# The second attention and feed-forward of a two-layer kernel as one pipeline over pairs of tiles

**Profile.** The page is one execution under the profiler, slowest core; times in us unless marked ns, Lnnn a source line. Parts: engine busy times, 40 slices in busy tenths (PEclk is TensorE's granted clock), DMA queues, the critical chain, the costliest instruction groups (busy, mean ns, idle before and its releaser), DMA issues.

```text
span 352.3 us, 8257 instructions
## 1 busy us (share of the span) xinstructions
PE 264.8 (75%) x2762; PEld 223.2 (63%) x2762; DVE 259.0 (74%) x684; ACT 174.1 (49%) x383; POOL 179.5 (51%) x234
## 2 busy tenths in 40 slices
PE   5688578887787969959999999723754576587954
PEld 4587455665566948839999987422533355487854
DVE  5899769999998387524666755665766766999992
ACT  3668466666662051225666644403322236568761
POOL 2545727898875017187776705476755345430000
PEclk9989969999999566978999999955555559999998
DMA  7115300103101100012443451111110000000001
GB/s 250 52 32 197 159 2 4 60 3 87 31 0 33 32 1 0 0 32 67 107 106 96 98 72 40 37 30 40 45 30 22 16 2 0 2 1 31 17 31 45
DMA packets 14145, 16.78 MB, mean 48 GB/s; under 512 B 2288, under 2 KB 11504, under 8 KB 13984
## 3 DMA queue, kind: packets, MB, share of 16 engines
q1 hardware_dynamic: 11840, 11.72, 10.7%
q0 software_dynamic: 2272, 4.66, 6.1%
HBM read 11.72 MB, written 4.65 MB: 46 GB/s over the span
## 4 chain that ended last, share of the span: by engine, by line
DVE 39%; PE 22%; issue 19%; POOL 12%; DMA 4%; ACT 2%; DVEq 0%; SPq 0%; POOLq 0%; ACTq 0%
POOL arena_f L1766 5%; DVE arena_f L1232 5%; DVE xn L1164 4%; POOL arena_f L1774 4%; DVE rowmax L1222 4%; DVE arena_f L1608 3%; DMA arena_f<-xn_rows,ids 3%; DVE arena_f L1627 2%; PE ps L455 2%; DVE moments L1148 2%; POOL rstd L1676 2%; PE ps L578 2%; DVE arena_f L1598 2%; PE ps L442 2%; DVE xT_lo L1169 2%
## 5 line engine op out<-in xcount | busy, mean ns | idle before, releaser
L1766 POOL DMA_INDIRECT arena_f<-xn_rows,ids x39 | 37.1, 950 | 13.4 <-issue 13.4
L1774 POOL DMA_INDIRECT arena_f<-y_rows,slot_u x32 | 31.7, 992 | 20.1 <-DMA y_rows<-arena_f 11.4
L1676 POOL TENSOR_TENSOR rstd<-veps,minus_half 128x2 f32<-128x2 f32 x32 | 22.9, 715 | 29.9 <-DVE veps L1157 26.9
L1169 DVE TENSOR_TENSOR xT_lo<-ps,xT_hi 128x128 fp32r<-128x128 f32 (+1 forms) x63 | 21.5, 342 | 15.4 <-ACT xT_hi L974 7.1
L336 PE MATMUL ps<-xT_hi,w_hi 128*128 128x256 f32 x48 | 15.9, 332 | 13.1 <-issue 7.5
L1164 DVE TENSOR_SCALAR xn<-x,mv,rstd 128x128 f32<-128x128 f32 x32 | 16.1, 571 | 11.2 <-POOL rstd L1676 10.9
L629 PE MATMUL ps<-down_x,arena_f 128*128 x156 | 23.9, 275 | 0.1
L1427 DVE TENSOR_TENSOR arena_f<-arena_f,ps 128x176 f32<-128x176 f32 x39 | 13.2, 338 | 13.5 <-ACT arena_f L980 10.1
L909 ACT ACTIVATE arena_f<-arena_f 128x1024 f32<-128x1024 f32 x16 | 16.9, 1057 | 12.1 <-DVE arena_f L1232 12.1
L904 ACT COPY arena_f<-ps 128x512 f32<-128x512 f32 x32 | 17.4, 589 | 10.4 <-PE ps L455 10.4
L1222 DVE TENSOR_REDUCE rowmax<-ps 128x8 f32<-128x512 f32 x32 | 20.5, 682 | 1.4 <-PE ps L442 1.4
(11 more groups left out here) (204 smaller groups left out, 925.1 us busy)
## 6 DMA issues: line engine op xcount, KB each, us to landing
y_rows<-arena_f SPq DMA_DIRECT2D x39, 64.0 KB
arena_f<-in_moe SPq DMA_DIRECT2D x4, 496.0 KB, 3.9
down_x<-in_down SPq DMA_DIRECT2D x1, 1408.0 KB, 7.9
arena_f<-in_ctx SPq DMA_DIRECT2D x8, 128.0 KB, 2.3
xn_rows<-xn_all SPq DMA_DIRECT2D x4, 256.0 KB, 3.3
out<-x SPq DMA_DIRECT2D x8, 128.0 KB, 1.9
x<-in_x SPq DMA_DIRECT2D x1, 768.0 KB, 6.2
arena_f<-xn_rows,ids POOLq DMA_INDIRECT x39
```

Of the source, the lines that this page charges most:

```text
L1169: return dve.tensor_tensor(out, src, high.bitcast(F32), ALU.subtract).then_inc(S[done], 1)
L1676: pool.tensor_tensor(rstd[:, cols], veps[:, cols], minus_half[:], ALU.pow).then_inc(S[f"rstd{norm}"], 1)
L1766: pool.indirect_dma_start(xg[:, b % 4], None, xn_d, bass.IndirectOffsetOnAxis(ap=ids[:, b:b + 1], axis=0)).then_inc(S[f"xg_in{b % 4}"], 16)
L1774: pool.indirect_dma_start(y_g[:, j], None, y_d, bass.IndirectOffsetOnAxis(ap=slot_u[:, j:j + 1], axis=0)).then_inc(S[f"yg_in{g % 2}"], 16)
```

**Starting point.**

| | before |
|---|---|
| median of three runs | 352.67 us |
| the profiled execution, its own time | 354.3 us |
| its span in the profile | 352.3 us |
| mean granted TensorE clock | 0.855 |
| busy, share of the span: TensorE / VectorE / ScalarE / GpSimd | 75% / 74% / 49% / 51% |

**Task.**

```python
# x: 32 x 64 x 128, that is 2048 tokens of 128 features (16 tiles of 128 tokens, 8 pairs of tiles)
x = x + L0_xattn(_layernorm(x), ctx, ctx, Wq, Wk, Wv, Wo)        # 16 heads
x = x + L0_ffn(_layernorm(x), ...)                               # 8 experts, the best 2 of each token, and a shared one
x = x + L1_xattn(_layernorm(x), ctx, Wq, bq, Wk, bk, Wv, bv)     # one head, 64 queries by 64 keys
x = x + L1_ffn(_layernorm(x), w1, b1, w2, b2)                    # 128 -> 512 -> 128

def _layernorm(x, eps=1e-05):
    m = jnp.mean(x, axis=-1, keepdims=True)
    v = jnp.var(x, axis=-1, keepdims=True)
    return (x - m) / jnp.sqrt(v + eps)

def _L1_xattn_ref(input_seq, condition_seq, Wq, bq, Wk, bk, Wv, bv):
    q = jnp.einsum('bsd,ed->bse', input_seq, Wq) + bq
    k = jnp.einsum('btd,ed->bte', condition_seq, Wk) + bk
    v = jnp.einsum('btd,ed->bte', condition_seq, Wv) + bv
    attn = jax.nn.softmax(jnp.einsum('bse,bte->bst', q, k), axis=-1)
    return jnp.einsum('bst,bte->bse', attn, v)

def _L1_ffn_ref(x, w1, b1, w2, b2):
    h = float2fix(jnp.einsum('bsd,df->bsf', x, w1) + b1, 8)     # rounded to multiples of 1/256
    h = pwlin_gelu_basic(h, 8, 8)        # GELU, linear between 33 breakpoints on [-4, 4]
    h = float2fix(h, 8)
    return float2fix(jnp.einsum('bsf,fd->bsd', h, w2) + b2, 8)
```

**Modification.** The second attention and the second feed-forward become one loop of rounds over the eight pairs. In round `r` pair `r` is in attention (`a`), pair `r - 1` in the first half of the feed-forward (`up`), pair `r - 2` in GELU and the second half (`down`), and pair `r - 3` is added to `x`. Both normalisations move to ScalarE (`x * rstd + shift`), `shift = -mean * rstd` is worked out on GpSimd; ScalarE makes a small activation that loads the table of Exp and one that loads the table of GELU in each round. The PSUM banks are single where they were double by parity. The extra matmuls go. `combine(0)` moves ahead of the last shared chunks.

```diff
@@ tensor
-            def keep_warm(n, bank):
-                for _ in range(n):
-                    pe.matmul(ps[:, bank, 0:PW], w_hi[:, 0:P], w_hi[:, 0:PW], start=True, stop=True)
...
             def ff_up(k):
-                if k >= 2:
-                    pe.wait_ge(S["n_ready"], k - 1)
+                if k >= 1:
+                    pe.wait_ge(S["n_ready"], k)
...
             def ff_down(k):
                 pe.wait_ge(S["yq_ready"], k + 1)
-                if k >= 2:
-                    pe.wait_ge(S["oq_ready"], k - 1)
+                if k >= 1:
+                    pe.wait_ge(S["oq_ready"], k)
...
-            for k in range(NITEM + 1):
-                if k + 3 < NITEM:
-                    ff_turn(k + 3)
-                if k + 2 < NITEM:
-                    ff_up(k + 2)
-                if k < NITEM:
-                    keep_warm(WARM_FF, 6)
-                if k >= 1:
-                    ff_down(k - 1)
+            q1_turn(0)
+            for r in range(NPAIR + 2):
+                a, up, down = r, r - 1, r - 2
+                if inside(a, NPAIR):
+                    q1_proj(a)
+                    scores1(a)
+                if inside(up, NPAIR):
+                    ff_turn(up)
+                if inside(a, NPAIR):
+                    p1_turn(a)
+                if inside(up, NPAIR):
+                    ff_up(up)
+                if inside(a, NPAIR):
+                    values1(a)
+                if inside(a + 1, NPAIR):
+                    q1_turn(a + 1)
+                if inside(down, NPAIR):
+                    ff_down(down)
@@ scalar
+            def normal(g, norm, to, ready):
+                act.wait_ge(S[f"rstd{norm}"], g + 1)
+                act.wait_ge(S[f"shift{norm}"], 2 * g + 2)
+                for i in range(2):
+                    t = 2 * g + i
+                    n = act.activation(to[:, i, :], x[:, t, :], ACT.Identity, scale=rstd[:, one(t)],
+                                       bias=shift[:, one(t)])
+                n.then_inc(S[ready], 1)
+            def load_table(f):
+                act.activation(spare[:, 0:1], quarter[0:1], f)
+            keep_y(NQ - 1)
+            load_table(ACT.Exp)
+            q1_normal(0)
+            for r in range(NPAIR + 3):
+                a, up, down = r, r - 1, r - 2
+                if inside(a, NPAIR):
+                    q1_high(a)
+                if inside(r - 3, NPAIR):
+                    ff_oq(r - 3)
+                if inside(down, NPAIR):
+                    ff_gelu(down)
+                if inside(a, NPAIR):
+                    q1_keep(a)
+                    if r >= 2:
+                        load_table(ACT.Exp)
+                if inside(up, NPAIR):
+                    ff_normal(up)
+                    ff_high(up)
+                if inside(a, NPAIR):
+                    exps1(a)
+                    keep_p1T(a)
+                    if r >= 1:
+                        load_table(ACT.Gelu)
+                if inside(a + 1, NPAIR):
+                    q1_normal(a + 1)
+                if inside(up, NPAIR):
+                    ff_n(up)
+                if inside(down, NPAIR):
+                    ff_yq(down)
@@ vector
+            add_shared(2)
+            for r in range(NPAIR + 3):
+                a, up, down = r, r - 1, r - 2
+                if inside(a, NPAIR):
+                    q1_low(a)
+                if r == 0:
+                    add_shared(3)
+                if inside(r - 3, NPAIR):
+                    ff_add(r - 3)
+                if inside(a + 1, NPAIR):
+                    combine(a + 1)
+                if inside(down, NPAIR):
+                    ff_diff(down)
+                if inside(a, NPAIR):
+                    diffs1(a)
+                if inside(down, NPAIR):
+                    ff_rise(down)
+                if inside(up, NPAIR):
+                    ff_low(up)
+                if inside(down, NPAIR):
+                    ff_y(down)
+                if inside(a, NPAIR):
+                    sums1(a)
+                    add_v(a)
+                if inside(up, NPAIR):
+                    ff_knots(up)
@@ gpsimd
             def rstds(g, norm):
...
+                if norm >= 2:
+                    pool.tensor_scalar(shift[:, cols], mv[:, cols, 0], -1.0, 1.0, ALU.mult,
+                                       ALU.mult).then_inc(S[f"shift{norm}"], 1)
+                    hold(pool, f"rstd{norm}", g + 1)
+                    hold(pool, f"shift{norm}", 2 * g + 1)
+                    pool.tensor_tensor(shift[:, cols], shift[:, cols], rstd[:, cols],
+                                       ALU.mult).then_inc(S[f"shift{norm}"], 1)
...
+            for g in range(NPAIR):
+                if g + 1 < NPAIR:
+                    rstds(g + 1, 2)
+                if g + 3 < NPAIR:
+                    gather_rows(g + 3)
+                rstds(g, 3)
```

More of the change, by code:

```diff
@@ L292, in two_layers @@
         quarter = sb("quarter", [P, 1])
+        fT_hi_, fT_lo_ = carve(arena_r, [2 * PW, 2 * PW])
+        fT_hi = fT_hi_.rearrange("p (s n) -> p s n", s=2)
+        fT_lo = fT_lo_.rearrange("p (s n) -> p s n", s=2)
+        shift = sb("shift", [P, NT])
+        spare = sb("spare", [1, 2])
         ident = const[:, C_ID:C_ID + P]
@@ L702, in _, with q1_turn, q1_proj, scores1 @@
                     up(n)
-            def q1_turn(g, s):
+            def q1_turn(g):
                 pe.wait_ge(S["axn_ready"], g + 1)
-                if after(g, 1):
+                if g >= 1:
                     pe.wait_ge(S["axT_lo"], g)
+                    pe.wait_ge(S["apT_kept"], g)
                 for i in range(2):
-                    mm = pe.transpose(ps[:, 0, i * P:(i + 1) * P], xn[:, s, i, :], ident)
+                    mm = pe.transpose(ps[:, 0, i * P:(i + 1) * P], xn[:, g % 2, i, :], ident)
                 mm.then_inc(S["axT_done"], 1)
-            def q1_proj(g, s):
+            def q1_proj(g):
                 pe.wait_ge(S["axT_hi"], g + 1)
                 pe.wait_ge(S["axT_lo"], g + 1)
-                if after(g, 1):
+                if g >= 1:
                     pe.wait_ge(S["aq_kept"], g)
-                split3(pe, ps[:, 7, 0:PW], W_Q1, xT_hi[:, s], xT_lo[:, s]).then_inc(S["aq_done"], 1)
-            def scores1(g, s):
+                else:
+                    pe.wait_ge(S["sh_added"], 2)
+                split3(pe, ps[:, 7, 0:PW], W_Q1, xT_hi[:, g % 2], xT_lo[:, g % 2]).then_inc(S["aq_done"], 1)
+            def scores1(g):
                 pe.wait_ge(S["aq_kept"], g + 1)
-                if after(g, 2):
-                    pe.wait_ge(S["adiff"], g - 1)
+                if g >= 1:
+                    pe.wait_ge(S["adiff"], g)
                 for i in range(2):
@@ L767, in _ @@
-            pe.wait_ge(S["silu_done"], NCH)
-            pe.wait_ge(S["prod_done"], NCH)
[L769 to L779, removed]
             def ff_turn(k):
-                t, nt = ITEMS[k]
-                pe.wait_ge(S["fxn_ready"], t // 2 + 1)
+                pe.wait_ge(S["fxn_ready"], k + 1)
@@ L788, in ff_turn @@
                     pe.wait_ge(S["fxT_lo"], k)
-                for i in range(nt):
-                    mm = pe.transpose(ps[:, 7, i * P:(i + 1) * P], xn[:, t // 2 % 2, t % 2 + i, :], ident)
+                else:
+                    pe.wait_ge(S["sh_added"], 3)
+                for i in range(2):
+                    mm = pe.transpose(ps[:, 4, i * P:(i + 1) * P], xn_all[:, 2 * k + i, :], ident)
                 mm.then_inc(S["fxT_done"], 1)
             def ff_up(k):
-                n = ITEMS[k][1] * P
@@ L804, in ff_up @@
                 mm.then_inc(S["up_done"], 1)
             def ff_down(k):
-                nt = ITEMS[k][1]
-                n = nt * P
                 pe.wait_ge(S["yq_ready"], k + 1)
-                if k >= 2:
-                    pe.wait_ge(S["oq_ready"], k - 1)
-                for i in range(nt):
-                    o = ps[:, 4 + k % 2, i * P:(i + 1) * P]
+                if k >= 1:
+                    pe.wait_ge(S["oq_ready"], k)
+                else:
+                    pe.wait_ge(S["sh_added"], NQ)
@@ L814, in ff_down @@
+                for i in range(2):
+                    o = ps[:, 1, i * P:(i + 1) * P]
                     pe.matmul(o, ones_r[:, 0:P], bias_r[:, B_DOWN:B_DOWN + P], start=True, stop=False)
                     for c in range(FC):
-                        mm = pe.matmul(o, yq[:, k % 2, c * n + i * P:c * n + (i + 1) * P],
+                        mm = pe.matmul(o, yq[:, k % 2, c * PW + i * P:c * PW + (i + 1) * P],
                                        wff[:, F_DOWN + c * P:F_DOWN + (c + 1) * P], start=False, stop=(c == FC - 1))
@@ L818, in ff_down @@
                 mm.then_inc(S["fd_done"], 1)
-            pe.wait_ge(S["axT_lo"], NPAIR)
-            pe.wait_ge(S["aq_kept"], NPAIR)
+            pe.wait_ge(S["silu_done"], NCH)
+            pe.wait_ge(S["prod_done"], NCH)
+            y_back(3)
             pe.wait_ge(S["bias_ready"], 2)
```

(147 more changed lines are left out.)

120 lines of the change are left out of this document (40 added, 80 removed).

**Estimate beforehand.** A serial loop through fixed engine orders bounds rounds at 14.1 to 17.6 us. Start 232, filling 18.5, six full rounds 85 to 105, emptying 22, add and store 3 give 360 to 381; middle 371 us, range 353 to 388.

**Effect.** The edit cost 7.0% of the run time.

The changed kernel took a median of 377.65 us in four runs (376.54 to 378.9), the kernel before 353.48 us beside it. The ratio is 1.0696, with a 95% interval of 1.0637 to 1.0755: slower by 7%. Some executions of these kernels fall into a slower state at a lower granted clock; medians here are of all runs, ratios and their intervals of the fast ones alone. The profiled execution took 376.54 us, with a span of 374.7 us, 22.4 us more than before.

A forecast was written before the change was run, and what follows sets the result against it.

The forecast's parts named there:

- one serial loop over two pairs: Joined stage: each round runs in series from yq over ff_down, oq, look-ups and next pair's attention to ff_up and n, 14.1 us.
- The size of a round: Joined stage: 14.1 us in series including 0.7 for handovers; at half clock ff_down and ff_up add some 3.5, giving 17.6.
- The reason given for the two clocks: TensorE busy about half a round; at a like share its clock was half in attention, full in the feed-forward.
- Two filling rounds: Start of the joined stage, from about 232 us: two rounds that fill the pipeline, put at 18.5 us.
- Emptying, last add and store: End of the kernel: two emptying rounds put at 22 us, last add and store at 3 us.
- The six full rounds: Middle of the joined stage: six rounds put at 85 to 105 us together.
- The second table load hides behind ff_up: ScalarE in each round: the second table load, 1.3 us, runs while ff_up does and adds nothing to the round.
- The first is in series: ScalarE in each round: the first table load, 1.3 us, counts in full in the chain, between q1_keep and normalise.
- it won nothing either, as predicted: Normalisations taken from VectorE (0.7 us a pair) and GpSimd were said to save nothing on this loop.
- VectorE's work: Joined stage: filling pays only if a round is no longer than VectorE's work in it, about 12 us.
- Its way to the other side: Better overlap: rounds of VectorE's 12 us, full clock, about 345 us, faster by 2%; chance 0.08 for faster by over 2%.

**Why the prediction of a slower kernel was right, point by point.**

The prediction was 371 us, with a range of 353 to 388, and slower by over 2% the likely case. Measured were 377.65 us against 353.48.

**The main cause, as forecast: one serial loop over two pairs.** The prediction read from the fixed orders that the second matmul of the feed-forward (`ff_down`) waits for the last step of a round on ScalarE, that the next pair's query projection on TensorE and the next look-ups on ScalarE both stand behind it, and that a round is therefore a chain of the steps of two pairs, and not the work of the busiest engine. The trace shows rounds of 15.2 us with the busiest engines at 10.45 us (VectorE) and 10.7 us (ScalarE). Before, a pair took 7.0 us in attention and 6.0 us in the feed-forward; joined it takes 14.9 us on average. Seven such dearer steps are 13.1 of the 22.4 us by which the span grew; filling and emptying the pipeline, less an earlier start of 1.7 us, are the other 9.3. With `ff_down` alone moved one place later in TensorE's order (and what reads it on ScalarE and VectorE with it), the kernel took 366.24 us: 11.4 of the 24.2 us of loss, with the same work. With two more VectorE operations per pair it took 377.46 us: VectorE's sum of work is not the limit, at least where they stood.

**The size of a round: 14.1 us at full clock, 17.6 at half.** Measured were 15.2. The clock did fall, granted 0.66 to 0.78 in a round, but at other steps than assumed: `ff_down` ran at full speed (2.3 us, as the prediction took from before), while the first matmul of the feed-forward (`ff_up`) ran at half (3.75 us where 2.2 was put in). With extra matmuls that held the clock at 1.00 a round took 13.8 us, close to the 14.1 of the sum. That kernel took 372.05 us, 5.6 us less; since the clock was not held in its first full round nor at its end, this is not all that the clock costs (some 13 us, as an estimate from the same rows), but rounds of 13.8 us are still too long to pay. A held clock should have given back 1.9 us a round and gave 1.4. No term of the sum stood for that: behind `ff_up`, ScalarE's table load and the next pair's normalisation ended only 0.7 us ahead of it, and became the longer branch. The reason given for the two clocks does not come out of its rows: it speaks of a like share of busy time, but TensorE was busy 4.5 of 10 us where the clock was half and 7.4 where it was full. Taking the middle between the two was a guess that came out about right.

**The terms at the ends were too small.** Two filling rounds were put at 18.5 us; the trace has 23.5, from the first normalisation at 232.25 us to the first look-up at 255.75. The granted clock was 0.50 from 232 to 250 us, and ScalarE waited 0.56 us for GpSimd: the first pair's statistics were there at 244.0, and its normalised input for the feed-forward was begun only at 246.47, because a gather (244.13) and the inverse root stood before the shift. How the rest of the 5 us divides was not separated. Emptying, last add and store were put at 25 us and took 28.7 (345.97 to 374.7), with `ff_down` at the lower clock twice (3.4 and 4.1 us). The six full rounds, 90.2 us, lay 5 us under the middle of their 85 to 105. So the terms at the ends, 8.7 us together, are what was mis-sized, and the full rounds gave 5 us of it back: 371 + 8.7 - 5 is the span of 374.7. The profiled execution's own time is 1.8 us above its span, which the sum left out, and the median 1.1 us above that. That 371 lies so near 377.65 is in part luck: errors of 8.7 and 5 us stood against each other.

**"The second table load hides behind ff_up": right in this order. "The first is in series": true, but worth less than its length.** Without any table load in the rounds the kernel took 374.49 us, 3.2 us less where six loads of 1.28 us stood in the loop, and the intervals of the two kernels overlap. VectorE's chain to `ff_low`, the last input of `ff_up` (combine, difference, maxima, rise), ended at 307.29, only 0.5 us ahead of the start of `ff_up` at 307.75, and takes over when ScalarE gets faster. The same held when the feed-forward's normalisation went back to GpSimd: 376.66 us, no difference that the runs can show. There VectorE's combine also became slower beside GpSimd, 1.61 us instead of 1.26. So the table loads are a small part of the loss at most, the move of this normalisation to ScalarE does not explain it, and it won nothing either, as predicted. The attention's normalisation was not moved back in any run.

**Where the hoped-for gain went.** Filling attention's idle time would pay if seven steps of the pipeline were short enough. Before, the first exponentials to the end took 352.3 - 240.62 = 111.7 us; after, filling (238.88 to 255.75) and the last look-up to the end (360.35 to 374.7) already take 16.9 + 14.3 us. The joined kernel starts 1.7 us earlier, so seven steps in 111.7 + 1.7 - 31.2 = 82.2 us, 11.7 us each, would only break even, and ScalarE alone works 10.7 us in one. The margin against perfect overlap was 1 us a round. The prediction held that a round must be no longer than VectorE's work, which it put at 12 us and which is 10.45. Its own terms already gave a limit: (352.3 - 232 - 18.5 - 25) / 6 = 12.8 us for each of six full rounds, under the 14.1 to 17.6 that it read, and less with the ends as measured. Its way to the other side, rounds of 12 us and 345 us in all, was priced too low: with its own terms it is 232 + 18.5 + 72 + 25 = 347.5 us, and with the filling and emptying that the trace shows, rounds of 12 us would end at a span of about 354 us, where the kernel before ended at 352.3.

**What stays open.** With `ff_down` moved and extra matmuls together the kernel took 365.28 us, where the sum of both effects would have been 361 and I expected 357. The two shorten the same stretch in part, and the clock was not held in that kernel. The rest of the loss, some 12 us, has no run that takes it away. That the single PSUM banks cost nothing is read from the waits of one round and not from a run. That another order of these steps would bring a round under 11.7 us is not excluded by any run; none was made.

**What to carry to other kernels.**

When two stages are joined to fill each other's idle time, write down, for each engine, the order of a round, and follow one chain until it comes back to where it began. A loop is closed wherever an engine's last step of a round feeds a step of another engine that stands ahead of the next round's first one. Where the longest such loop takes more than the busiest engine's work, it is the round; when it is cut, the next one takes over, here at 13.8 us. Then work out the round length at which filling and emptying are paid for before building anything; by the trace of the changed kernel it was 11.7 us, and the busiest engine alone needed 10.7. When a step in the loop is made shorter, look for the branch just behind it: here it stood 0.5 us away, and took most of the 1.4 us a round that was removed with a table load.

**What the runs showed of the hardware that was not expected.**

GpSimd's smallest operations became long beside VectorE. The shift of 128 x 2 takes 0.2 us alone, and up to 1.17 us in the joined stage. The timeline of after shows what it waited for:

```profile
290.41 1.22 DVE L1547 SCALAR_TENSOR_TENSOR arena_f<-arena_f 128x1024 f32<-128x1024 int32 x1
...
290.51 1.16 POOL L1608 TENSOR_SCALAR shift<-mv 128x2 f32<-128x2 f32 x1
```

VectorE's operation ends at 291.63, GpSimd's at 291.67. The inverse root of 128 x 2 went from 0.72 us on average over the whole kernel to 0.95. The Trainium skill has a rule for this, in "SBUF — State Buffer", section "SBUF: two separate sides": VectorE, in an operation with two SBUF inputs, and a GpSimd operation that reads SBUF take one pair of ports by an exclusive lock, and the later one blocks until the earlier has ended. The trace agrees: the shift started 0.10 us behind VectorE's operation and ended 0.04 us behind it. It cost nothing here in a full round, since GpSimd isn't in the loop.

A table load costs the engine its 1.28 us and no gap beside it: in one round it starts at 303.42, 0.02 us after the operation before it has ended, and ends at 304.70, and the next starts at 304.71. The small activation that calls for it adds 0.11 us until the next one starts. The Trainium skill, "ScalarE: Activation LUTs", section "What ACT_TABLE_LOAD costs", gives about 1283 ns for the load, which agrees, and about 1380 ns more for a drain with each switch, which does not: no such gap stands before or behind any of the 14 loads of the joined stage.

The same extra matmuls did not do the same in another order. With them in three waits of a round (8, 6 and 4) the granted clock was 0.99 to 1.00 (2.4 GHz) in the full rounds behind the first. With two of the three (8 and 4), and `ff_down` moved into the place of the third, a round had 0.88 on average: right behind the eight extra matmuls the scores took 0.70 us instead of 0.45 and `ff_down` 3.5 us instead of 2.3, at the level of 1.2 GHz, until the clock rose again ahead of `ff_up`. TensorE had been idle for 2.9 us before the query projection that stands ahead of those eight; where the clock was held, the projection had followed `ff_down` without a gap.
